# Products of states and queries in 64x64 tiles, and one more tap product shared out, in a four-layer kernel

### What does this kernel compute?

```python
xBC = causal_conv1d(xBC, conv_w, conv_b)        # 4 taps
x, Bm, Cm = split(xBC)
cum = jnp.cumsum(a_log, axis=2)
seg = jnp.exp(cum[:, :, :, None, :] - cum[:, :, None, :, :])
cb = jnp.einsum('bcihn,bcjhn->bcijh', Cr, Br)
scores = jnp.where(mask, seg * cb, 0.0)         # causal
y_intra = jnp.einsum('bcijh,bcjhp->bcihp', scores, xr)
# y_inter: the same with the state carried from the chunk before
y = y_intra + y_inter
```

### Which lines change?

The products are made in four blocks of 64 keys for each head, each against the queries from its first key on (256, 192, 128 and 64 columns). Blocks 0 and 2 lie on one half of the output partitions and 1 and 3 on the other; the second sequence has the halves swapped. So keys 0 to 63 and 64 to 127 are swapped for the second sequence also in x and in the cumulative sums (two matmuls with the identity in place of a transpose), and its mask is an addition of a constant tile by GpSimd in place of a select. Further, the last tap of B of pairs 2 to 14 is done as that of C: a product by ScalarE, an addition by GpSimd; VectorE waits for the product and does two taps. A few small buffers are shared or narrowed.

```diff
+            def turn_keys(b, dst, src, one):
+
+                if b == 0:
+                    return pe.transpose(dst, src, one)
+                pe.matmul(dst[KEYS:P, :], src[:, 0:KEYS], one, start=True, stop=True)
+                return pe.matmul(dst[0:KEYS, :], src[:, KEYS:P], one, start=True, stop=True)
...
                     cb = both_cb[n // 2 % 2]
-                    pe.matmul(cb[:, e, 0:SEQ], B[:, o:o + P], C[:, o:o + SEQ], start=True, stop=True)
-                    return lambda: pe.matmul(cb[:, e, SEQ:TRI], B[:, o + P:o + SEQ],
-                                             C[:, o + P:o + SEQ], start=True, stop=True)
+
+                    def half_chunk(j):
+                        keys = slice((j + b) % 2 * KEYS, ((j + b) % 2 + 1) * KEYS)
+                        first = KEYS * (j % 2) + SEQ * (j // 2)
+                        return pe.matmul(cb[keys, e, first:(SEQ, TRI)[j // 2]], B[:, o + j * KEYS:o + (j + 1) * KEYS],
+                                         C[:, o + j * KEYS:o + SEQ], start=True, stop=True)
+
+                    return half_chunk
...
-                    for second in [products(n) for n in (2 * g, 2 * g + 1)]:
-                        mm = second()
+                    both = [products(n) for n in (2 * g, 2 * g + 1)]
+                    for j in (0, 1, 3, 2):
+                        for half_chunk in both:
+                            mm = half_chunk(j)
                     mm.then_inc(plan.fills(("CB", p, b)), 1)
...
+                            if w == 0 and p in shared_taps:
+                                pe.wait_ge(b_conv_sum.sem, b_conv_sum.at(r, shared_taps.index(p) + 1))
...
+                def b_tap_product(p):
+
+                    key, n = ("BC", p, 0), shared_taps.index(p)
+                    if n > 0:
+                        act.wait_ge(b_conv_sum.sem, b_conv_sum.at(r, n))
+                    x = plan[key][:, :].rearrange("p (b l) -> p b l", b=SEQS)[:, :, 0:SEQ - TAPS + 1]
+                    act.activation(first_product, x, ACT.Copy, scale=conv_w[:, 2 + p, 0:1]).then_inc(b_tap3.sem, 1)
...
                         first_tap(("BC", p + 2, b), bc[:, (p + 2) % 3, b, :], 2 + 16 * b + p + 2)
+                        if b == 0 and p + 2 in shared_taps:
+                            b_tap_product(p + 2)
...
-                        pool.affine_select(diagonal, diagonal, pattern=[[0, 2], [1, P]], base=0,
-                                           channel_multiplier=-1, compare_op=ALU.is_ge,
-                                           fill=1e30).then_inc(masked.sem, 1)
+                        if steps[g][1] == 0:
+                            pool.affine_select(diagonal, diagonal, pattern=[[0, 2], [1, P]], base=0,
+                                               channel_multiplier=-1, compare_op=ALU.is_ge,
+                                               fill=1e30).then_inc(masked.sem, 1)
+                            continue
+                        pool.tensor_tensor(diagonal, diagonal, late_keys[:, :].unsqueeze(1).broadcast_to([P, 2, P]),
+                                           ALU.add).then_inc(masked.sem, 1)
                     p = g // 2
+                    if g % 2 == 0 and p in shared_taps:
+
+                        n = shared_taps.index(p) + 1
+                        pool.wait_ge(b_tap3.sem, b_tap3.at(r, n))
+                        pool.wait_ge(*plan.drained(("BC", p, 0), r))
+                        settle(pool)
+                        x = bc[:, p % 3, 0, :].rearrange("p (b l) -> p b l", b=SEQS)[:, :, TAPS - 1:SEQ]
+                        pool.tensor_tensor(x, x, first_product, ALU.add).then_inc(b_conv_sum.sem, 1)
...
+                    if w == 0 and p in shared_taps:
+                        dve.wait_ge(b_tap3.sem, b_tap3.at(r, shared_taps.index(p) + 1))
+                        tap(r, 1, [bc_chunk(p, w)], taps_done)
+                        tap_and_drain(r, 2, *bc_chunk(p, w))
+                        return
```

More of the change, by code:

```diff
@@ L32 @@
 HALF = GROUP // 2
+KEYS = P // 2
 TRI = 3 * P
@@ L146, in sandwich @@
         earlier = sb("earlier", [P, P], BF16)
+        late_keys = sb("late_keys", [P, P])
         ones_bf = sb("ones_bf", [P, P], BF16)
-        zeros_bf = sb("zeros_bf", [P, 512], BF16)
+        zeros_bf = sb("zeros_bf", [P, P], BF16)
+        zeros_wide = zeros_bf[:, :].unsqueeze(1).broadcast_to([P, 512 // P, P])
         ones = sb("ones", [P, 1])
@@ L217, in sandwich @@
         CROWS = len(crow)
+        nmax = sb("nmax", [P, 2, 2, P])
         cum_tok = sb("cum_tok", [P, TILES, HEADS])
         sg = xc
+        shared_taps = list(range(2, PAIRS - 1))
+        first_product = nmax[:, :, :, :].rearrange("p a i q -> p (a i q)").rearrange("p (b l) -> p b l", b=SEQS)[:, :, TAPS - 1:SEQ]
         last_product = yg[:, 1, :].rearrange("p (b l) -> p b l", b=SEQS)[:, :, TAPS - 1:SEQ]
@@ L252, in sandwich @@
         v_pad = sb("v_pad", [P, TILES, AHEADS // 2, 2, 32])
-        nmax = sb("nmax", [P, 2, 2, P])
         turned_o = [tmp[:, e, :].rearrange("p (b d) -> p b d", d=32) for e in range(2)]
@@ L268, in sandwich @@
         slot = sb("slot", [P, TILES, TOPK])
-        over = sb("over", [P, TILES, TOPK])
+        over = wk_moe[:, :, :]
         wts = sb("wts", [P, ROUNDS, TILES * TOPK])
@@ L411, in sandwich @@
         conv_sum = signal("conv_sum", PAIRS - 3)
+        b_tap3 = signal("b_tap3", len(shared_taps))
+        b_conv_sum = signal("b_conv_sum", len(shared_taps))
         decayed = signal("decayed", 64)
@@ L798, in _ @@
             sp.dma_start(xin[:, :, :], A["x"][0:GROUP, :].rearrange("(t p) d -> p t d", p=P)).then_inc(x_in, 16)
-            for dst, name in ((ident[:, :], "ident"), (iota[:, :], "iota"), (parity[:, :], "parity"),
+            for dst, name in ((ident[:, :], "ident"), (iota[:, :], "iota"), (parity[:, :], "parity"), (late_keys[:, :], "late_keys"),
                               (cstage[:, 1, 0:2 * P], "qkey_mask"),
@@ L989, in _ @@
         def _(pe):
-            pe.wait_ge(consts_in, 144)
+            pe.wait_ge(consts_in, 160)
             pe.wait_ge(*plan.before(("T", "mix", 0), -1))
@@ L994, in _ @@
             for n in range(16):
-                pe.matmul(plan.of(("T", "mix", 0), -1)[:, :], zeros_bf[:, 0:P], zeros_bf[:, :], start=True, stop=True)
+                pe.matmul(plan.of(("T", "mix", 0), -1)[:, :], zeros_bf[:, :], zeros_wide, start=True, stop=True)
             for j in range(2):
@@ L1077, in _ @@
                 for t in range(TILES):
-                    mm = pe.transpose(plan["cumT"][:, t * HEADS:(t + 1) * HEADS],
-                                      cumP[:, t * P:(t + 1) * P], ident[0:HEADS, 0:HEADS])
+                    mm = turn_keys(t // 2, plan["cumT"][:, t * HEADS:(t + 1) * HEADS],
+                                   cumP[:, t * P:(t + 1) * P], ident[0:HEADS, 0:HEADS])
                 mm.then_inc(plan.fills("cumT"), 1)
@@ L1091, in _ @@
                     for t in range(TILES):
-                        mm = pe.transpose(plan[("XT", c)][:, t * P:(t + 1) * P],
-                                          xc[:, c, t * P:(t + 1) * P], ident[:, :])
+                        mm = turn_keys(t // 2, plan[("XT", c)][:, t * P:(t + 1) * P],
+                                       xc[:, c, t * P:(t + 1) * P], ident[:, :])
                     mm.then_inc(plan.fills(("XT", c)), 1)
@@ L1165, in _ @@
                             pe.wait_ge(*plan.before(("Y", c), r))
-                            pe.matmul(plan[("Y", c)][:, :], zeros_bf[:, 0:P], zeros_bf[:, :], start=True,
+                            pe.matmul(plan[("Y", c)][:, :], zeros_bf[:, :], zeros_wide, start=True,
                                       stop=False, skip_group_check=True).then_inc(plan.fills(("Y", c)), 1)
@@ L1410, in _ @@
         def _(act):
-            act.wait_ge(consts_in, 144)
+            act.wait_ge(consts_in, 160)
             def turned(stage, j, r, scale=None):
@@ L1649, in spread_rows @@
                 settle(pool)
+            pool.wait_ge(consts_in, 160)
             for r in range(ROUNDS):
@@ L1745, in _ @@
                 ahead_rmsnorm(0, j)
-            dve.wait_ge(consts_in, 144)
+            dve.wait_ge(consts_in, 160)
             dve.tensor_copy(ident_bf[:, :], ident[:, :])
@@ L1878, in routed_slots @@
                 link(dve.tensor_reduce(slot[:, :, :], prod, AX.X, ALU.add))
-                link(dve.tensor_scalar(over[:, :, :], slot[:, :, :], float(CAP), float(4 * SLOTS),
+                link(dve.tensor_scalar(over, slot[:, :, :], float(CAP), float(4 * SLOTS),
                                        ALU.is_ge, ALU.mult))
@@ L1883, in routed_slots @@
                                               ALU.mult, ALU.add))
-                link(dve.tensor_tensor(slot[:, :, :], slot[:, :, :], over[:, :, :], ALU.add))
+                link(dve.tensor_tensor(slot[:, :, :], slot[:, :, :], over, ALU.add))
                 link(dve.scalar_tensor_tensor(place[:, :, :], group_f[:, :, :], -float(P), slot[:, :, :],
@@ L2342, in _layouts @@
```

(1 more changed line is left out.)

### What did one profiled run look like?

How to read it: one execution, slowest core, us unless ns; L and a number is a source line. 1 busy time by engine, 2 the same in 40 slices (tenths; PEclk the granted TensorE clock), 3 DMA queues, 4 the chain that set the end, 5 groups by cost and what they waited for, 6 DMA issues and landing times.

```text
span 1151.1 us, 19064 instructions
## 1 busy us (share of the span) xinstructions
PE 1024.7 (89%) x6708; PEld 627.3 (54%) x6712; DVE 801.0 (70%) x1787; ACT 531.5 (46%) x1130; POOL 317.2 (28%) x577
## 2 busy tenths in 40 slices
PE   7999897899999998988999998998998998986466
PEld 3455554654455666654555666654555676565342
DVE  4899525678999646678998646779897536766135
ACT  3787411346777211456785212447885212421212
POOL 3344101131443011132442101233442001223442
PEclk9999898899999999999999999999999999988778
DMA  6999200004443000004432001005447104024728
GB/s 209 316 302 301 71 1 19 1 2 118 135 135 112 1 0 19 19 2 148 131 131 90 1 1 37 1 14 160 130 134 213 52 1 128 2 60 115 226 93 311
DMA packets 74591, 113.44 MB, mean 99 GB/s; under 512 B 6151, under 2 KB 64526, under 8 KB 73600
## 3 DMA queue, kind: packets, MB, share of 16 engines
q1 hardware_dynamic: 71808, 104.42, 29.0%
q0 software_dynamic: 1536, 3.60, 1.1%
q10 hardware_dynamic: 1152, 4.19, 0.9%
HBM read 93.39 MB, written 19.40 MB: 98 GB/s over the span
## 4 chain that ended last, share of the span: by engine, by line
PE 66%; DVE 14%; ACT 7%; issue 7%; POOL 3%; another core or an unknown queue 2%; DMA 1%; SPq 0%; DVEq 0%; POOLq 0%; ACTq 0%
PE bank L950 26%; PE bank L1106 4%; PE bank L1019 4%; DVE hf L1779 3%; PE bank L1257 3%; PE bank L1122 3%; PE bank L1215 2%; PE bank L1301 2%; PE bank L1304 2%; PE bank L963 2%; PE bank L1107 2%; POOL rs L1618 2%; PE bank L1034 2%; PE bank L941 1%
## 5 line engine op out<-in xcount | busy, mean ns | idle before, releaser
L950 PE MATMUL bank<-uT,w_in 128*128 128x512 f32 (+1 forms) x584 | 272.3, 608 | 8.4 <-DVE hf L1779 5.9
L1779 DVE SCALAR_TENSOR_TENSOR hf<-bank,conv_w,hf 128x510 f32<-128x510 f32 (+2 forms) x280 | 204.1, 744 | 26.3 <-ACT hf L1464 13.7
L950 PEld LDWEIGHTS bank<-uT,w_in 128*128 128x128 f32 (+1 forms) x584 | 102.3, 188 | 128.8 <-issue 91.5
L1464 ACT ACTIVATE hf<-bank,conv_b,conv_w 128x512 f32<-128x512 f32 x128 | 98.6, 770 | 79.9 <-PE bank L950 79.9
L1618 POOL TENSOR_TENSOR rs<-ve,half 128x2 f32<-128x2 f32 x56 | 38.9, 695 | 298.6 <-DVE ve L1923 298.5
L950 PE MATMUL bank<-uT,w_gu 128*128 128x512 f32 x224 | 99.0, 593 | 0.0
L1106 PE MATMUL bank<-hf 64*128 64x256 f32 x512 | 86.2, 413 | 13.1 <-issue 7.7
L1668 POOL TENSOR_TENSOR hf<-hf,yg 128x506 f32<-128x506 f32 x52 | 65.8, 1266 | 80.7 <-DVE hf L1793 53.7
L1442 ACT ACTIVATE xc<-bank 128x512 f32<-128x512 f32 x44 | 26.3, 597 | 117.5 <-PE bank L950 77.1
L2215 DVE TENSOR_REDUCE nmax<-bank 128x2 f32<-128x256 f32 (+1 forms) x128 | 65.4, 553 | 20.3 <-PE bank L1304 18.1
L950 PEld LDWEIGHTS bank<-uT,w_gu 128*128 128x128 f32 x224 | 42.3, 190 | 46.6 <-issue 45.9
(11 more groups left out here) (333 smaller groups left out, 2127.4 us busy)
## 6 DMA issues: line engine op xcount, KB each, us to landing
hf<-cum_dram SPq DMA_DIRECT2D x32, 384.0 KB, 3.7
dec<-cum_dram SPq DMA_DIRECT2D x32, 384.0 KB, 3.6
tmp<-cum_dram SPq DMA_DIRECT2D x32, 384.0 KB, 3.6
x<-cum_dram SPq DMA_DIRECT2D x32, 384.0 KB, 3.6
y_dram<-xf SPq DMA_DIRECT2D x16, 512.0 KB, 5.9
w_in<-in_w_in SPq DMA_DIRECT2D x1, 3584.0 KB, 11.5
w_in<-in_w_egu SPq DMA_DIRECT2D x6, 512.0 KB, 9.1
w_in<-y_dram ACTq DMA_DIRECT2D x5, 512.0 KB, 9.3
```

The costliest lines, as they stand in the source:

```text
L950: mm = pe.matmul(plan[key][0:n, :], w[:, k, cols], uT[:, k, :], start=k == 0, stop=k == DC - 1)
L1464: act.activation(dst, plan[key][:, :], ACT.Identity, bias=conv_b[:, j:j + 1], scale=conv_w[:, j, TAPS - 1:TAPS]).then_inc(tap0.sem, 1)
L1779: ins = dve.scalar_tensor_tensor(d, x, conv_w[:, j, TAPS - 1 - s:TAPS - s], d, ALU.mult, ALU.add)
```

### How long did it take before?

| | before |
|---|---|
| time, median of 3 | 1152.87 us (1152.72 to 1153.07) |
| the profiled execution's own time | 1152.81 us |
| its span | 1151.1 us |
| PE busy | 1024.7 us (89%) |
| PEld busy | 627.3 us (54%) |
| DVE busy | 801.0 us (70%) |
| ACT busy | 531.5 us (46%) |
| POOL busy | 317.2 us (28%) |
| mean granted TensorE clock | 0.961 |

### What was expected?

The prediction took TensorE, busy 91 of 95 us in the scans, to set the pace. Its sum was 1152.9 - 16 (smaller products) - 6 (VectorE's relief) + 8 (ScalarE's product) = 1139 us, 1128 to 1150 at 8 in 10.

### What happened to the run time?

The edit hardly moved the run time (+0.41%).

The changed kernel takes 1157.53 us (median of 12, 1153.76 to 1160.48) against 1152.93 us of the kernel before, timed beside it (median of 12, 1151.05 to 1154.62). The ratio is 1.0041, with a 95% interval of 1.0028 to 1.0054: 0.4% slower, where 1.2% faster was forecast (1139 us). The profiled execution of the changed kernel has a span of 1157.8 us, against 1151.1 before, and a mean granted clock of 0.962, against 0.961, so the clock is not the difference.

A forecast was written before the change was run, and what follows sets the result against it.

The forecast's parts named there:

- the tiles' smaller products: TensorE's products in the scans: 0.25 us less a pair, 16 us for 64 pairs, all on the path.
- VectorE's relief: VectorE loses one of five taps a pair; TensorE's short waits for drained banks shrink, 4 to 8 us, counted as 6.
- ScalarE's product: About 0.6 us on ScalarE between B's first tap and the decays, delaying C's bank; counted as 8 us lost.
- stall: TensorE waits 0.6 us for C's bank in each second pair, freed after 5.6 us, wanted after 5.0; 15 us if unhidden.
- I count half: Of the 15 us that TensorE's waits for C's bank would cost if nothing hides them, 8 us were counted.
- strongest rival: 64x64 tiles save nothing, ScalarE's chain costs 15 us against 6 of relief: about 1161 us; slower by over 0.2%: 0.11.
- the full stall: Longer ScalarE chain makes TensorE wait the full 15 us, against 6 us of relief.
- GpSimd stayed off the path: GpSimd, busy 38 of 95 us, gets about 1.8 us more a pair, stays below the pace, additions off the path.

### Why was the prediction wrong?

**The main cause.** The time was forecast at 1139 us and was 1157.53, against 1152.93 before. What made the kernel slower is ScalarE's new product of B, 0.68 us, which stands in ScalarE's order between the first tap of B and the decays, and so ahead of the first tap of C. C's PSUM bank is filled in each pair; the one that is filled in the pair without the multiplication with x is freed at the end of this chain, and TensorE, which wants it in the pair after, waits for it. With the shared tap alone, without the tiles, the kernel took 1162.13 us beside 1151.42. With the product cut to 64 of 506 columns and every wait kept, which leaves the last tap out for most tokens, the product took 0.37 us less, the cycle of two pairs of heads, the piece that repeats through a scan, 0.37 us less (11.84 in place of 12.21), and the kernel 1149.61 us beside 1151.44. With the same work in another order, C's first tap and product ahead of the decays, the steady cycle was 11.31 us and the kernel took 1147.21 us beside 1151.42; the same move in the kernel before was worth nothing (1150.99 us). Cutting GpSimd's new addition of B in the same way left the cycle at 12.21 us and the kernel at 1158.55 us.

**The sum by its terms.** The prediction was 16 us for the tiles' smaller products, 6 for VectorE's relief, and 8 against them for ScalarE's product. The two halves of the change were timed apart:

| | forecast | measured |
|---|---|---|
| tiles | -16 us | +1.6 alone; about -6 on top of the shared tap |
| shared tap (relief and stall) | -6 + 8 = +2 us | +10.7 alone |
| both | -14 us | +4.6 |

So about half of the miss is the gain of the tiles, and half the price of the shared tap.

**The gain of the tiles was counted as wholly on the path.** The prediction gave 0.25 us to the smaller products in each of 64 pairs. The products did get shorter by that much: 1.26 us (321.66 to 322.92), against 1.51 before (330.15 to 331.66; the 1.56 that the prediction read has a short wait for B's bank in it). But the saving counts only where TensorE does not wait for a bank later in the same pair. With the tiles alone the cycle fell by 0.26 us, not by 0.5, because in each second pair VectorE's three taps free B's bank no earlier than before; the four scans fell by 4.5 us and the time not at all (1153.05 beside 1151.42). A lower granted clock in those runs may account for some 3 us of this, by the estimate in the last section. In the changed kernel, where C's bank ends the wait in the second pair, the tiles likewise help in one pair of two: the shared tap alone has a cycle of 12.46 us, both together 12.21. The Trainium skill, page "TensorEngine Tiling (Array Packing)", section "PSUM Bottleneck", says that tiling speeds up TensorE but not the emptying of PSUM, which may then bind. This case agrees: the wait that takes the gain back, 0.24 us with the tiles alone, is for a bank to be drained, though for that of a projection and not of the tiled products.

**The stall was named, and mis-sized.** The prediction had the mechanism: it said that C's bank would be freed 5.6 us after B is full, and the trace shows 5.58. Two steps after it failed. It put the moment at which TensorE wants the bank at 5.0 us, as in the kernel before, although another term of the same sum made TensorE's side quicker; with the stall taken away by the other order TensorE started on C after 4.69 us. So the stall cost about 0.9 us in a steady cycle (12.21 less the 11.31 of the unstalled order), not 0.6. And "I count half", 8 us of 15, had nothing behind it: every one of the 24 full cycles of the four scans took 12.21 us. The two steps together would have been seen in the sum of one cycle: 11.90, less 0.25 for the one pair in which the tiles help, plus 0.6 for the bank, is 12.25 us by the prediction's own numbers, longer than before; 12.21 was measured. How much of the time the stall is worth in all is known only roughly: taking it away by the other order made the scans 11.9 us shorter and the kernel about 10 us faster, but that order has other waits in its place.

**VectorE's relief brought next to nothing.** The prediction gave 6 us to the tap that VectorE loses. VectorE's busy time in a stretch of 95 us fell from 85 to 76 us, but the tap of 0.75 us did not come off the path: VectorE now waits for ScalarE's product before its own taps of B, and B's bank is free only 0.20 us sooner (2.97 us after ScalarE's start on it, 3.17 before), while TensorE, with quicker products, still waits 0.20 us for it (0.18 before). Into C's chain, which had next to no slack, went a product of 0.68 us. Only two cycles of a scan show the relief that was forecast: the first one fell from 13.25 to 12.95 us in three of the four scans, and the one around the y output from 12.43 to 12.21, no more than 0.5 us a scan together.

**The rival and the claims that held.** The prediction's strongest rival said 1161 us, because the tiles save nothing and the stall comes through in full. The time came near to it, but half of its reason was wrong: the loads and switches of the 64x64 tiles did not eat the columns (1.26 us for products that were estimated at 1.30). Its other half, the full stall, is what happened. GpSimd stayed off the path of the steady cycle, with 64 of 95 us busy.

### What carries over to other kernels?

Moving work off a busy engine pays only if the engine that takes it has room at that place in its order, not on average: here ScalarE was busy 74 of 95 us, and yet 0.68 us put ahead of a bank's first reader made the cycle 0.56 us longer (12.46 with the shared tap alone, 11.90 before). Nor is time that an engine saves to be counted in a pair in which it then waits for a bank. Before such a move, write out one cycle from "bank full" to "bank free" for each bank, with each engine's fixed order, and compare it with the moment the next writer comes; if the new link is longer than the slack, change the order in the same edit, as the changed kernel with the decays behind C's first tap did (1147.21 us beside 1151.42). The Trainium skill, page "Perfetto Trace Analysis", section "Optimization Strategy", reads a gap that repeats on the engine that should be saturated as a possible lack of buffers; here the 0.76 us stall repeated in each cycle, behind a bank that is taken again one pair later, and whether a further bank would have closed it was not tried.

### What did the runs show of the hardware?

The two halves of the output partitions were worked on side by side. The products of two heads and two sequences in 64x64 tiles, 16 matmuls in float32 that leave 32 records, took 1.26 us, and the two blocks of before, with 8 matmuls, 1.51. That is 0.83 of the time, as 320 columns are 0.83 of 384: the time went with the columns of one half, and twice the records cost nothing that can be seen.

Short dips of the clock blur single stretches. Each of the last two stretches between scans took 161.4 or 161.5 us where its granted clock was 1.00 and 162.7 to 163.1 where it was 0.99, in the kernel before, the changed one and the tiles alone; the clock was at its lower level (1.2 GHz in place of 2.4) for a few us in the longer ones. Scans compare best where both had 1.00: 91.2 us before, 92.4 changed, 93.7 with the shared tap alone, 90.1 with the tiles alone.

Not settled is why the tiles alone, with scans 4.5 us shorter, did not make the kernel faster. The three stretches between scans and the rest behind the last took 748.7 us before and 753.7 with the tiles alone. The granted clock of the rest was 0.90 before (270.2 us) and 0.89 here (272.8 us), which points to the clock for a part of it, but no run isolates this. In the changed kernel that sum was 750.1 us. The timed runs of the tiles alone had the lower clock too (0.958 on average, against 0.962), which is worth some 3 us by an estimate: over 25 runs of the kernel before, a straight line gives 0.8 us more for each 0.001 less. Why the clock was lower stays open.
